# Relation stage of a graph network: four neighbouring rows per partition instead of four rows 128 apart

### Which function is being tuned?

```python
# layer 3: relation messages, summed by row (the source index)
deg = segment_sum(ones, row, n)
deg_inv = where(deg > 0, rsqrt(maximum(deg, 1.0)), 0.0)
norm = deg_inv[row] * deg_inv[col]
msg = einsum('ebd,bdf->ef', comps[edge_type][:, :, None] * x[col][:, None, :], bases)
out = segment_sum(msg * alpha[edge_type] * norm[:, None], row, n)
...
x = x + out                                  # residual sum (X2 -> X3)
h = maximum(layernorm(x), 0.0)
# layer 4 projects the nodes first; the kernel stores this product as "proj"
x_proj = concatenate([h[src], efeats], axis=1) @ W_proj_w.T + W_proj_b
...
h = relu((h_neigh + h) @ W_out_w.T + W_out_b)
```

### What does the change do?

In each turn, partition p now holds rows 4p to 4p+3 of the turn's 512 rows, where it held rows p, p+128, p+256 and p+384. Loads of scat and X2 and the stores of X3 and proj follow the new order, so that one partition's four rows are one run of memory. The transposed copy hT is written by ScalarE with a stride of four elements, so that the store of H3T is laid out as before; TensorE reads it with the same stride. The inverse root degrees are needed in the new order too: at the start of the relation phase ScalarE issues a DMA that writes dinv_src (128 partitions x 100) transposed, element by element, to a table in device memory, DINV, and at the end of the phase it loads them from there as dinv_quad, in runs of four floats.

```diff
--- before.py
+++ after.py
@@ -1225,6 +1225,11 @@
                        [(0, turn), (2, mix), (10, turn_normed), (12, base_first), (14, base_second)])
 
 
+def quad_of(table, i):
+
+    return table[i * (Q * P):(i + 1) * (Q * P), :].rearrange("(p n) f -> p n f", n=Q)
+
+
 def relation_project_phase(nc, S, t):
 
     TURNS, WD, DEPTH, SLOTS = S.NTP // Q, F + HEADS, 3, 3
@@ -1254,8 +1259,8 @@
                 if i >= DEPTH:
                     sp.wait_ge(dv, 1 + (i - DEPTH) * E + 2 + Q)
                 for q in range(COPIES):
-                    sp.dma_start(parts[:, k, q, :].rearrange("p (n f) -> p n f", n=Q), tiles_of(t["scat"][q], i * Q, Q)).then_inc(loaded[k], 16)
-                sp.dma_start(x_q[:, k, :, :], tiles_of(t["X2"], i * Q, Q)).then_inc(loaded[k], 16)
+                    sp.dma_start(parts[:, k, q, :].rearrange("p (n f) -> p n f", n=Q), quad_of(t["scat"][q], i)).then_inc(loaded[k], 16)
+                sp.dma_start(x_q[:, k, :, :], quad_of(t["X2"], i)).then_inc(loaded[k], 16)
 
         @block.vector
         def _(v):
@@ -1267,7 +1272,7 @@
                 if i >= SLOTS:
                     v.wait_ge(stored[i % SLOTS], landed(i))
                 for q in range(Q):
-                    link(v.scalar_tensor_tensor(res[:, i % SLOTS, q, :], total[:, q, :], t["dinv_src"][:, i * Q + q:i * Q + q + 1], x_q[:, k, q, :],
+                    link(v.scalar_tensor_tensor(res[:, i % SLOTS, q, :], total[:, q, :], t["dinv_quad"][:, i * Q + q:i * Q + q + 1], x_q[:, k, q, :],
                                                 ALU.mult, ALU.add), q == Q - 1)
                 for q in range(Q):
                     link(v.bn_stats(stats[:, q:q + 1, :], res[:, i % SLOTS, q:q + 1, :]), q == Q - 1)
@@ -1301,7 +1306,7 @@
         def _(act):
             def store_products(i):
                 act.wait_ge(dv, 1 + (i + 1) * E + C + Q // 2 if i < TURNS - 1 else 1 + TURNS * E + Q // 2)
-                act.dma_start(tiles_of(t["proj"], i * Q, Q), prod[:, i % SLOTS, :, :]).then_inc(stored[i % SLOTS], 16)
+                act.dma_start(quad_of(t["proj"], i), prod[:, i % SLOTS, :, :]).then_inc(stored[i % SLOTS], 16)
 
             act.wait_ge(dv, 1)
             for q in range(extra):
@@ -1316,8 +1321,8 @@
                 for q in range(Q):
                     act.activation(h_q[:, q, :], res[:, i % SLOTS, q, :], ACT.Relu, bias=mean[:, q:q + 1], scale=var[:, q:q + 1]).then_inc(acted, 1)
                 act.wait_ge(pe_done, i * 2 + 1)
-                act.activation(hT[:, i % SLOTS, :], ps_h[:, :], ACT.Copy).then_inc(acted, 1)
-                act.dma_start(tiles_of(t["X3"], i * Q, Q), res[:, i % SLOTS, :, :]).then_inc(stored[i % SLOTS], 16)
+                act.activation(hT[:, i % SLOTS, :].rearrange("f (p q) -> f q p", q=Q), ps_h[:, :].rearrange("f (q p) -> f q p", q=Q), ACT.Copy).then_inc(acted, 1)
+                act.dma_start(quad_of(t["X3"], i), res[:, i % SLOTS, :, :]).then_inc(stored[i % SLOTS], 16)
                 act.wait_ge(acted, i * CA + CA)
                 act.dma_start(t["H3T"][:, i * (Q * P):(i + 1) * (Q * P)], hT[:, i % SLOTS, :]).then_inc(stored[i % SLOTS], 16)
             store_products(TURNS - 1)
@@ -1335,7 +1340,7 @@
                 if i:
                     pe.wait_ge(dv, 1 + i * E + C + Q // 2)
                 for q in range(Q):
-                    mm = pe.matmul(ps_b[:, q, 0:WD], hT[:, i % SLOTS, q * P:(q + 1) * P], t["node_wT"][:, :], start=True, stop=True)
+                    mm = pe.matmul(ps_b[:, q, 0:WD], hT[:, i % SLOTS, :].rearrange("f (p q) -> f q p", q=Q)[:, q, :], t["node_wT"][:, :], start=True, stop=True)
                 mm.then_inc(pe_done, 1)
 
 
@@ -1370,6 +1375,7 @@
         loaded = [sem(f"loaded{k}") for k in range(R4)]
         landed = [sem(f"landed{j}") for j in range(J)]
         src_spread, dst_spread, prep, idx_in = sem("src_spread"), sem("dst_spread"), sem("prep"), sem("idx_in")
+        dinv_out, dinv_in = sem("dinv_out"), sem("dinv_in")
         spread, mixed, summed = sem("spread"), sem("mixed"), sem("summed")
         same_made, dst_copied = sem("same_made"), sem("dst_copied")
         lhs_made, msg_copied, out_copied = sem("lhs_made"), sem("msg_copied"), sem("out_copied")
@@ -1418,6 +1424,7 @@
         def _(act):
             act.dma_start(idx_all[:, :], t["IDX"]).then_inc(idx_in, 16)
             act.wait_ge(idx_in, 16)
+            act.dma_start(t["DINV"].rearrange("(n p) -> p n", p=P), t["dinv_src"][:, :], allow_slow_non_contiguous=True).then_inc(dinv_out, 16)
             act.sem_inc(dst_copied, 1)
             act.sem_inc(msg_copied, R2)
             act.sem_inc(out_copied, R2)
@@ -1443,6 +1450,9 @@
                 act.wait_ge(summed, n + 1 + R4)
                 act.activation(out[:, k, :, :].rearrange("p j f -> p (j f)"), ps_sum[k][:, :], ACT.Copy).then_inc(out_copied, 1)
             pipelined(act, S, t, [(2, copy_dst), (1, copy_msg), (0, copy_out)])
+            act.wait_ge(dinv_out, 16)
+            act.dma_start(t["dinv_quad"][:, :].rearrange("p (n q) -> p n q", q=Q), t["DINV"].rearrange("(n p q) -> p n q", p=P, q=Q)).then_inc(dinv_in, 16)
+            act.wait_ge(dinv_in, 16)
 
         @block.vector
         def _(v):
@@ -2404,6 +2414,7 @@
     t = {
         "T9": dram("T9", (P, S.NGP * J)),
         "IDX": dram("IDX", (P, S.NGP * J), I32),
+        "DINV": dram("DINV", (S.NTP * P,)),
         "rows": dram("rows", (S.NGP, IDS + 3 * BASES, GE), BF16),
         "scat": [dram(f"scat{k}", (S.NR, F)) for k in range(COPIES)],
         "HB": dram("HB", (S.NR, BASES * F)),
@@ -2441,6 +2452,7 @@
         t["deg_src"] = own("deg_src", [P, S.NT])
         t["dinv_in"] = own("dinv_in", [P, S.NTP])
         t["dinv_src"] = own("dinv_src", [P, S.NTP])
+        t["dinv_quad"] = own("dinv_quad", [P, S.NTP])
         for n in EARLY:
             t[n] = own(n, [P, WEIGHTS[n]])
         t["x"] = a["x"]
```

### What did one profiled run look like?

How to read it: one execution, slowest core, us unless ns; L and a number is a source line. 1 busy time by engine, 2 the same in 40 slices (tenths; PEclk the granted TensorE clock), 3 DMA queues, 4 the chain that set the end, 5 groups by cost and what they waited for, 6 DMA issues and landing times. The chain is left out here.

```text
span 10243.1 us, 142879 instructions
## 1 busy us (share of the span) xinstructions
PE 7238.8 (71%) x34582; PEld 5586.8 (55%) x34582; DVE 4896.1 (48%) x12591; ACT 1790.5 (17%) x3973; POOL 7214.9 (70%) x7466
## 2 busy tenths in 40 slices
PE   2555555554666666667988888888883788888887
PEld 2444444443333333334777777777772566666665
DVE  6444444444666666664222222222226466666666
ACT  1111111111111111111222222222222111111111
POOL 3666666666666766665888888888881766766764
PEclk7555555555555555555777777777775555555555
DMA  7222222222222222223444444444447333333332
GB/s 247 58 58 61 58 60 58 60 58 63 73 78 75 78 75 78 75 78 74 56 55 55 55 55 56 55 56 55 55 53 218 80 80 80 80 81 80 81 79 60
DMA packets 809416, 765.69 MB, mean 75 GB/s; under 512 B 128472, under 2 KB 701362, under 8 KB 809073
## 3 DMA queue, kind: packets, MB, share of 16 engines
q0 software_dynamic: 375872, 414.65, 24.5%
q1 hardware_dynamic: 340391, 271.94, 8.7%
q10 hardware_dynamic: 92938, 77.03, 2.4%
HBM read 544.72 MB, written 224.78 MB: 75 GB/s over the span
## 5 line engine op out<-in xcount | busy, mean ns | idle before, releaser
L1408 POOL DMA_INDIRECT scat<-msg_out,msg_idx x1564 | 2429.9, 1554 | 491.0 <-issue 322.0
L723 POOL DMA_INDIRECT L_rows<-H,L_slot x1568 | 1513.2, 965 | 690.8 <-issue 378.8
L988 POOL DMA_INDIRECT L_rows<-H,L_slot x1568 | 1504.6, 960 | 684.0 <-issue 370.2
L1998 POOL DMA_INDIRECT soft_rows<-proj,soft_slot x1564 | 1496.8, 957 | 674.6 <-issue 377.8
L1501 PE MATMUL msg_ps_msg<-msg_hb,msg_lhs 128*128 128x128 f32 x6272 | 1600.7, 437 | 1.4 <-DVE msg_lhs L1474 1.4
L1501 PEld LDWEIGHTS msg_ps_msg<-msg_hb,msg_lhs 128*128 128x128 f32 x6272 | 1492.9, 328 | 189.0 <-issue 187.0
L1474 DVE SCALAR_TENSOR_TENSOR msg_lhs<-msg_dst_sp,msg_node,msg_ps_c 128x512 f32<-128x512 f32 x784 | 551.3, 745 | 2053.4 <-ACT msg_dst_sp L1429 2052.2
L859 PE MATMUL L_sum<-L_onehot,L_rows 128*128 128x64 f32 x3136 | 715.1, 404 | 983.7 <-DMA L_rows<-H,L_slot 867.4
L1195 PE MATMUL L_sum<-L_onehot,L_rows 128*128 128x64 f32 x3136 | 761.9, 425 | 845.0 <-DMA L_rows<-H,L_slot 763.3
L1195 PEld LDWEIGHTS L_sum<-L_onehot,L_rows 128*128 128x128 f32 x3136 | 698.0, 327 | 1033.1 <-issue 598.5
L859 PEld LDWEIGHTS L_sum<-L_onehot,L_rows 128*128 128x128 f32 x3136 | 654.5, 309 | 1075.2 <-issue 700.3
(11 more groups left out here) (365 smaller groups left out, 10344.0 us busy)
## 6 DMA issues: line engine op xcount, KB each, us to landing
L_rows<-H,L_slot POOLq DMA_INDIRECT x3136, 2.5
msg_hb<-HB SPq DMA_DIRECT2D x392, 128.0 KB
soft_at_in<-in_edge_attr_dram SPq DMA_DIRECT2D x195, 256.0 KB
scat<-L_zeros SPq DMA_DIRECT2D x64, 408.0 KB, 5.4
rel_parts<-scat SPq DMA_DIRECT2D x100, 256.0 KB, 5.2
HB<-L_prod ACTq DMA_DIRECT2D x49, 512.0 KB, 3.0
scat<-msg_out,msg_idx POOLq DMA_INDIRECT x1564, 3.3
soft_rows<-proj,soft_slot POOLq DMA_INDIRECT x1564
```

The source lines that it names most:

```text
L723: pool.indirect_dma_start(rows[:, k, j, :], None, t["H0"], bass.IndirectOffsetOnAxis(ap=slot[:, k, j:j + 1], axis=0)).then_inc(gathered[k] ...
L988: pool.indirect_dma_start(rows[:, k, j, :], None, t["H1"], bass.IndirectOffsetOnAxis(ap=slot[:, k, j:j + 1], axis=0)).then_inc(gathered[k] ...
L1408: pool.indirect_dma_start(t["scat"][j], bass.IndirectOffsetOnAxis(ap=idx[:, k, j:j + 1], axis=0), out[:, k, j, :], None, compute_op=ALU.ad ...
L1998: pool.indirect_dma_start(rows[:, s % SC, j, :], None, t["proj"], bass.IndirectOffsetOnAxis(ap=slot[:, s, j:j + 1], axis=0)).then_inc(gath ...
```

### What were the times without the change?

| what | before |
| --- | --- |
| time, median of 3 runs | 10,245.1 us (10,244.97 to 10,245.96) |
| the profiled execution's own time | 10,244.91 us |
| its span | 10,243.1 us |
| busy share PE / DVE / ACT / POOL | 71% / 48% / 17% / 70% |
| mean granted TensorE clock | 0.585 of full speed |
| relation_project_phase in the trace | about 7,709 to 7,904 us |
| bytes moved per slice of 256 us, around this phase | 218 GB/s, against 53 to 80 GB/s beside it |

### What was expected?

The prediction took VectorE's work and the ScalarE-TensorE hand-over to bound projection turns, and GpSimd's scatters the relation phase. Terms -3 + 17 + 1 = +15 gave 10,260 us, with four-byte pieces 10,262 us; range 10,241 to 10,300 us.

### What happened to the run time?

The kernel needs nearly the same time, 0.27% more.

| | before | after |
| --- | --- | --- |
| time, median of 13 runs each | 10,246.2 us (10,244.97 to 10,250.09) | 10,273.92 us (10,270.34 to 10,278.25) |
| the profiled execution's own time | 10,244.91 us | 10,275.64 us |
| its span | 10,243.1 us | 10,273.8 us |

The ratio is 1.0027, with a 95% interval of 1.0019 to 1.0036: the change made the kernel slower by 27.7 us, or 0.27%.

The account below looks back on a forecast made before the run.

Parts of the forecast that it names:

- a sum of +15: Whole kernel: -3 us at the projection phase's edges, +17 for the write of DINV, +1 for loading dinv_quad.
- no transfer limits the projection phase: Projection phase: VectorE waits for a transfer once, 7.5 us; a turn of about 7.0 us is set by VectorE and hand-over.
- The upper tail: Write of DINV: small pieces cost two to three times the price of 512 bytes, giving 10,285 to 10,300 us.
- The strided write of the transposed copy: Projection phase: strided copy and strided weight reads move the same elements, 0 us; bad case +0.1 us a turn, +2.5 us.
- The write of DINV: Start of relation phase: 12,800 pieces hold ScalarE's queue as the first load of x did; phase starts 16 to 17 us later.
- nothing gave the delay of the first scatter back: Relation phase, set by GpSimd's scatters: nothing behind makes up its start 16 to 17 us later.
- The gain of the longer runs: Projection phase: only the first load and last store get shorter, 1 to 2 us at either edge, -3 us.
- The load of dinv_quad: End of relation phase: 3,200 pieces have from 7699.3 to 7709 to land; counted as +1 us.

### Why was the prediction right in its direction and wrong in its terms?

Forecast were 10,262 us (10,241 to 10,300), or +17 us: a sum of +15 and a little more for pieces of four bytes. Measured were 10,273.9 us and +27.7 us. Slower by over 0.2%, which came, had been given 0.42, less than the 0.55 for a change within 0.2%. That no transfer limits the projection phase, and that the table costs more than longer runs give, held. Two terms were wrong, in opposite directions, and one was missing. (The upper tail's 10,285 us does not follow from its premise: twice a hold of 20 us gives about 10,280 us.)

**The main cause: the strided write of the transposed copy, counted as 0.** The forecast said that strided copy and reads "move the same elements" and gave 0, at worst 2.5 us. The copy took 1,071 ns in place of 597, and it stands on the hand-over that sets the turn: VectorE's wait for TensorE's product rose from 32.8 to 46.5 us over 25 turns, the projection phase from 195.4 to 208.0 us. With copy and reads contiguous and every transfer left as changed, the phase took 193.0 us and the kernel 15.3 us less. With only TensorE's reads left strided it took 195.1 us: the write is worth 12.9 us, the reads 2.1 us. With the same permutation moved from the write to the read side of ScalarE's copy, the copy was back at 597 ns. What the forecast left out is not how many elements move, but at what step the engine writes them, on the one chain that has no slack.

**The write of DINV, the table of inverse root degrees: right place, wrong mechanism, half the size.** The forecast had ScalarE's queue held for about 20 us by 12,800 descriptors, by analogy with the first loads of x, and counted +17 us. The issue took 0.37 us. Instead the DMA engines worked at 12,800 small pieces for 34.7 us, TensorE waited 19.8 us for the loads of hb (the node products that the messages are made from) issued around them where it had waited 11.2, and GpSimd's first scatter came 31.9 us behind the load of the indices instead of 24.0 us. From that load to the projection's first one it was 8.9 us more: nothing gave the delay of the first scatter back, as forecast. With the same bytes written in runs of 400 B this stretch took 1.1 us more than before and TensorE's wait for hb was 11.4 us. The kernel took 11.5 us less than the changed one; 7.7 of them lie in this stretch, 4.4 ahead of it, where the write cannot act. On a second chip, with the table alone added to the kernel before, the relation phase took 12.8 us more than in the trace of before, which is of another chip. The Trainium skill (DMA: Bandwidth & Descriptors, Rules for kernel authors) says that a strided last dimension becomes one descriptor per element. The trace agrees: 16,033 more packets under 512 B, where 12,800 elements and 3,200 runs of 16 B were added. The Trainium skill (DMA: Bandwidth & Descriptors, Queues, rings and completion order) has each DMA engine take packets in turn from the queues that have work. The late loads on SyncE's queue beside ScalarE's write fit that; no run here shows the turns themselves.

**The gain of the longer runs: -3 us, about right in size.** With the contiguous copy the projection phase was 2.4 us shorter than before (193.0 against 195.4 us), 1.8 us in the run that also undid the small pieces. The forecast put all of it at the first load and the last store. Up to VectorE's first sum of a turn it was 0.6 us in the first run and nothing in the second; in both, 0.9 us came behind the last such sum and 0.9 us, unforeseen, between first and last. 48,000 packets less on SyncE's queue bought no more than that, since loads had held VectorE up once, for 7.5 us, and still did for 7.2 us. The load of dinv_quad, the table's way back, counted as +1 us, was hidden.

**Missing, and left open: the stretch ahead of the relation phase.** In the changed kernel's trace the load of the indices starts 8.7 us later than in the trace of before, though no instruction ahead of it was changed; the first gathers already start 6.2 us later, at 141.4 in place of 135.2 us. The difference begins in the first loads of x: the issue of their last part takes 9.7 us in place of 8.6, and VectorE's last statistics of x begin 4.5 us later. This is not one odd execution of the changed kernel. In all seven traces of kernels with the new table, on at least two chips, that issue takes 9.7 to 9.8 us, the last statistics begin 4.4 to 5.2 us later than before, and the load of the indices starts at 4,778.0 us or later. Against them stands a single trace without the table, which was not taken beside the experiments, so that the chip remains as a rival. The medians speak against it: with strided write, strided reads and small pieces undone, the kernel was still 3.5 us above before on one chip, though the interval holds no difference at all, and the sum of its trace's parts, 5.8 us of them ahead of the relation phase, gives 3.3 us. Declaring the table last did not bring the earlier start back, on another chip. Every one of these kernels also has the new tile dinv_quad in SBUF, which no run took out. So some 4 to 9 us, by the traces of these kernels on the first chip and of the changed one, probably belong to the presence of the new table or tile; what in it costs them is not shown.

The two errors pulled apart: 17 counted for 9, and 0 for 15; the stretch ahead, with no term at all, brought another 8.7 us by the traces. The total fell into the range, but that was luck and not the sum.

### What carries over to other kernels?

A layout that gives transfers longer runs has to be paid for somewhere in the core. Find where the stride goes, and put it where the chain has slack or where it is free: here a stride in ScalarE's read of PSUM cost nothing, and the same permutation in its write cost 0.47 us a turn in the copy alone. Before longer runs are bought, look at what waits for a transfer in the phase at hand: here VectorE did once, for 7.5 of 195 us. A small table transposed element by element is no small transfer: 51 KB occupied the DMA engines for 35 us beside loads that the phase just begun was waiting for.

### What did the runs show of the hardware?

ScalarE's copy of 128x512 elements of f32 from PSUM takes 597 ns with a contiguous output, 1,071 ns with an output step of 16 bytes, and again 597 ns with a contiguous output and an input step of 512 bytes in PSUM. The Trainium skill (SBUF — State Buffer, Door 1: The DMA port swizzle) says that accesses within one 16-byte line of SBUF run at full rate, that each step to a new line costs, and that one can stride 4 f32 elements for free. A step of just 4 elements puts every element on a new line. For ScalarE's write the trace agrees with the cost per line, at 1,071 ns for 597; if "4 for free" is read as a step of 4, it does not hold, and the measurement decides. TensorE's weight reads at that step cost little, 2.1 us over the 100 products of the phase. A write of 12,800 elements of 4 bytes took 34.7 us to land, in the other kernels that had it 30.5 to 32.7 us and once 40.0; if it was spread evenly over 16 DMA engines, 34.7 us is an estimated 43 ns per element on each. Its issue took 0.37 us, so a short issue says nothing about how long the transfer will occupy the engines.
